# Moving stream items between the head and the levels of a delta-rule round

**Trace summary.** How to read it: one execution, slowest core, us unless ns; L and a number is a source line. 1 busy time by engine, 2 the same in 40 slices (tenths; PEclk the granted TensorE clock), 3 DMA queues, 4 the chain that set the end, 5 groups by cost and what they waited for, 6 DMA issues and landing times. The chain is left out here.

```text
span 4754.6 us, 89274 instructions
## 1 busy us (share of the span) xinstructions
PE 4164.6 (88%) x31444; PEld 3297.0 (69%) x31444; DVE 3279.5 (69%) x7394; ACT 2680.5 (56%) x5359; POOL 881.3 (19%) x715
## 2 busy tenths in 40 slices
PE   2699999999999999999999999999999999797994
PEld 1477777777777777777777777777777777685773
DVE  5877777777777777777777777777777777642111
ACT  2566666666666666666666666666666666522220
POOL 3111111111111111111111111111111111121003
PEclk8799999999999999999999999999999999998997
DMA  4000100010001100010001000100010001153222
GB/s 136 5 13 13 20 13 11 12 20 14 13 13 19 15 13 12 11 21 14 13 12 20 12 12 13 20 14 12 12 19 14 13 13 20 35 175 100 79 90 84
DMA packets 496328, 138.81 MB, mean 29 GB/s; under 512 B 419873, under 2 KB 480801, under 8 KB 495361
## 3 DMA queue, kind: packets, MB, share of 16 engines
q1 hardware_dynamic: 484992, 114.09, 11.7%
q0 software_dynamic: 4608, 12.59, 0.8%
q10 hardware_dynamic: 6272, 6.29, 0.4%
HBM read 76.17 MB, written 56.32 MB: 28 GB/s over the span
## 5 line engine op out<-in xcount | busy, mean ns | idle before, releaser
L855 DVE SCALAR_TENSOR_TENSOR cv<-raw,cw,cv 128x512 f32<-128x512 f32 x1386 | 1132.8, 822 | 34.1 <-ACT cv L740 1.4
L568 PE MATMUL pj<-xnT,w_h 128*128 128x512 f32 x1848 | 882.9, 607 | 120.0 <-ACT cv L740 105.5
L739 ACT COPY raw<-pj 128x512 f32<-128x512 f32 x462 | 273.9, 593 | 756.9 <-PE pj L568 756.8
L568 PEld LDWEIGHTS pj<-xnT,w_h 128*128 128x128 f32 x1848 | 320.9, 190 | 416.1 <-issue 254.1
L1021 DVE SCALAR_TENSOR_TENSOR xs<-tb,sm,xs 96x128 f32<-96x128 f32 x512 | 138.0, 339 | 549.6 <-PE tb L665 549.6
L752 ACT ACTIVATE xs<-pj,sm 96x128 f32<-96x128 f32 x1024 | 287.4, 364 | 196.1 <-PE pj L572 196.1
L1049 POOL TENSOR_TENSOR edx<-edx,qmask 96x512 f32<-96x512 f32 x66 | 83.6, 1267 | 1512.5 <-ACT edx L725 1483.5
L748 ACT ACTIVATE kd<-pj,sm 96x128 f32<-96x128 f32 x1024 | 288.1, 364 | 87.8 <-PE pj L572 87.8
L740 ACT ACTIVATE cv<-pj,cw 128x512 f32<-128x512 f32 x462 | 317.5, 687 | 0.0
L568 PE MATMUL pj<-xnT,w_g 128*128 128x512 f32 x256 | 187.0, 872 | 114.8 <-ACT edx L725 114.8
L1061 POOL TENSOR_TENSOR og<-rt,gate 128x512 f32<-128x512 f32 x65 | 104.4, 1607 | 975.1 <-ACT cv L740 713.2
(11 more groups left out here) (282 smaller groups left out, 9205.8 us busy)
## 6 DMA issues: line engine op xcount, KB each, us to landing
o_dram<-og SPq DMA_DIRECT2D x64, 256.0 KB, 3.5
o_in<-o_dram SPq DMA_DIRECT2D x64, 256.0 KB, 4.9
zd_dram<-zl SPq DMA_DIRECT2D x65, 144.0 KB, 2.2
ud_dram<-up SPq DMA_DIRECT2D x520, 9.0 KB
zt<-zd_dram SPq DMA_DIRECT2D x520, 9.0 KB
w1s<-in_L_ffn_w SPq DMA_DIRECT2D x8, 1024.0 KB, 6.4
w2s<-in_L_ffn_w SPq DMA_DIRECT2D x8, 1024.0 KB, 9.9
w_h<-in_w_heads SPq DMA_DIRECT2D x9, 896.0 KB, 5.0
```

What stands on the lines that cost most here:

```text
L568: mm = pe.matmul(bank, w, src, start=(h2 == 0), stop=(h2 == KD_ - 1))
L739: act.copy(raw[:, tile, :, CS - 1:], bank)
L855: dve.scalar_tensor_tensor(out=cv[:, tile, :, :], in0=raw[:, tile, :, i:i + C], scalar=cw[:, tile, i:i + 1], in1=cv[:, tile, :, :], op0=AL ...
```

**Timings so far.**

| | before |
|---|---|
| median of three runs | 4763.12 us (4759.19 to 4767.49) |
| the profiled execution | 4759.15 us |
| its span | 4754.6 us |
| TensorE matmul busy (PE) | 4164.6 us, 88% |
| TensorE weight load busy (PEld) | 3297.0 us, 69% |
| VectorE busy (DVE) | 3279.5 us, 69% |
| ScalarE busy (ACT) | 2680.5 us, 56% |
| GpSimd busy (POOL) | 881.3 us, 19% |
| mean granted TensorE clock | 0.961 of full speed |

**Task.**

```python
q = _short_conv(x @ Wq, conv_q)   # 4 taps, then silu; k and v likewise, 3 of each per token
beta = 2.0 * sigmoid(x @ Wb); g = -exp(A_log) * softplus(x @ Wa + dt_bias)
q = _l2norm(q) * d ** (-0.5); k = _l2norm(k)
def step(S, inp):
    qt, kt, vt, bt, gt = inp
    S = S * exp(gt)
    for i in range(nh):                       # nh = 3
        kS = einsum('bhd,bhde->bhe', k_i, S)
        S = S + b_i * (k_i (v_i - kS))
    return S, einsum('bhd,bhde->bhe', qt, S)
...
o = o * rsqrt(mean(o * o) + 1e-05) * rms_weight
o = o * silu(x @ Wg)
```

**Modification.** The order of the stream changes, and one wait is added. PRE has four items instead of six: the projections 0, 1, 2 and one set of V transposes. Level 0 has projections 3 and 4 with V transposes 1 and 2. The decay products `d` and `s` go from level 2 (and its slot behind) into the first slot of level 1. The second slot of level 1 has the last V transposes, the first K transposes and projection 5. Level 2 has the other three sets of K transposes, projection 6 and the gate. ScalarE walks the same list, and VectorE and the DMA queue find their items by it. The added wait holds the outputs until every item of the round has been evicted.

```diff
 ORDER = [4, 5, 6, 0, 1, 2, 3]
-PRE = [("c", 0), ("c", 1), ("vn", 0), ("c", 2), ("vn", 1), ("c", 3)]
-SLOTS = [([("c", 4), ("vn", 2)], [("vn", 3), ("kn", 0)]),
-         ([("c", 5), ("kn", 1)], [("kn", 2), ("c", 6)]),
-         ([("kn", 3), ("d", 0)], [("s", 0), ("g", 0)])]
+PRE = [("c", 0), ("c", 1), ("vn", 0), ("c", 2)]
+SLOTS = [([("c", 3), ("vn", 1)], [("c", 4), ("vn", 2)]),
+         ([("d", 0), ("s", 0)], [("vn", 3), ("kn", 0), ("c", 5)]),
+         ([("kn", 1), ("kn", 2)], [("c", 6), ("kn", 3), ("g", 0)])]
 STREAM = PRE + [s for a, b in SLOTS for s in a + b]
...
                     mm.then_inc(S["su"], 1)
 
+                pe.wait_ge(S["item_out"], base + NS)
                 outputs(0)
                 outputs(1)
                 updates(0)
```

**Effect.** The kernel now needs 8.9% more time.

| | before | after |
|---|---|---|
| median | 4761.15 us (4 runs) | 5187.18 us (4 runs, 5185.43 to 5188.57) |
| ratio to before | | 1.0892, 95% interval 1.0873 to 1.0911 |
| span of the profiled execution | 4754.6 us | 5184.0 us |
| mean granted TensorE clock | 0.961 | 0.915 |

The change costs 426 us, 6.7 us for each of the 64 rounds: well outside the predicted range.

A forecast was written before the change was run, and what follows sets the result against it. TensorE is the busy engine, but VectorE sets its pace ahead of L648. A 0.65 us gain, less 1.4 us of bank waits and 1.0 us of clock, loses 1.75 us a round, 112 us over 64 rounds: 4875 us, range 4735 to 4965.

The forecast's parts named there:

- VectorE sets the start of that product: Level 0 second product (L648): VectorE works without a gap to the mask at L1002, so L648 starts when it did.
- a shorter head only lengthens TensorE's wait: Ahead of the level 0 second product: TensorE's wait grows from 1.70 us to about 4.2 us.
- the clock would fall there: In front of the level 0 second product: a wait of over 4 us brings the granted clock down, costing 1.0 us.
- the gate would stop waiting for the decay exponentials and run at full clock: Late in the round: the gate's 1.79 us wait and its 3.37 us run instead of 1.95 us both go, 3.2 us.
- the clock term: Level 0 second product: of the 1.4 us that the low clock cost the gate, 1.0 us a round counted as lost.
- 2.55 us of work moved behind the wait: Level 0: a projection and V transposes taken out of the head move behind the wait, onto the path, 2.55 us.
- new bank waits: Projection 5 behind the last V transposes' eviction, the gate behind projection 6's eviction: an estimated 0.7 us each.
- 1.8 us at the gate: Gate projection, late in the round: its 1.79 us wait for the decay exponentials should go, with the decay product a level earlier.
- The strongest rival: Clock holds through the longer wait, neither bank delays TensorE: only 0.65 us gained, about 4721 us; faster given chance 0.22.

**Why the prediction failed in size.**

**The main cause.** The change shortened what TensorE does ahead of the second product of level 0, while VectorE, which that product waits for, kept its pace. TensorE's wait grew from 1.70 to 4.37 us in the rounds shown, and from 1.4 to 4.3 us in the mean; the granted clock fell from 1.00 to 0.50 (from 2.4 to 1.2 GHz), and it stayed low for about 10 us of every round. Filling the wait with repeated projections, all else as changed, took 5187 us to 4951 us, and the half clock from 10.7 to 2.2 us a round; lengthening the same wait in the old kernel by one idle VectorE operation took 4760 us to 5172 us, of which the delay itself is only 160 us. So the longer wait is shown to bring the clock down, both ways.

**The split of the 426 us.** The old kernel's rounds without half clock take 60.52 us, its mean round 61.58 us: the clock cost it 1.06 us a round. The changed order, in those rounds of the kernel with the filled wait that had no half clock, takes 63.61 us, and the mean round of the changed kernel 68.26 us: its clock costs 4.65 us. So of 6.7 us a round about 3.6 us are the clock (230 us over 64 rounds) and 3.1 us the order (198 us). The changed kernel itself has no round without half clock, so this split leans on the kernel with the filled wait.

**What held.** The prediction said that VectorE sets the start of that product, so that a shorter head only lengthens TensorE's wait, to about 4.2 us. The time from the end of a round to that product is 20.06 us before and after, and the wait is 4.37 us. The prediction also said that the clock would fall there, and that the gate would stop waiting for the decay exponentials and run at full clock (0.83 us of wait instead of 1.79, 1.98 us of work instead of 3.37, in the rounds shown). Slower was the likeliest of its three outcomes.

**The step that failed first: the size of the clock term.** The prediction counted 1.4 us given back at the gate and 1.0 us lost in level 0, a net gain of 0.4 us. Measured is a net loss of 3.6 us. The price was taken from the gate, where the old kernel's low clock lasted 3.4 us in most rounds. In level 0 it lasts 10.2 us: the second product there (32 instructions of 48 columns) took 5.15 us instead of the 2.75 us of the kernel with the filled wait, and projection 4 with a set of V transposes behind it 4.2 us instead of 2.2. The gate's own loss was smaller than counted as well: 1.4 us in 42 of 63 rounds, not in all.

**The second: the order.** At full clock the prediction's terms come to 2.15 us (2.55 us of work moved behind the wait, 1.4 us of new bank waits, less 1.8 us at the gate); measured is 3.1 us. The two bank waits came as foreseen, 0.78 and 0.83 us instead of 0.7 each. Missing was the wait of the last V transposes for the decay exponentials, 0.65 us. And the gate's 1.8 us was no pure gain: at full clock the old level 2, from its second product to the state products, took 5.58 us with that wait in it, and the new one takes 6.64 us, as projection 6 and a set of K transposes now stand there. The two errors, 4.0 and 0.95 us a round, come to about 315 us over 64 rounds, near the 312 us from 4875 to 5187 us.

**The strongest rival.** A faster kernel, through a clock that holds and no wait for the two banks, did not come: the clock fell and both of these waits came. And by the rounds with no half clock (63.61 us in the kernel with the filled wait, 60.52 us in the old one) this order would be slower at full clock too.

**Which part of the change pays.** The move of the decay products alone, with the old head and level 0 and the added wait kept, took 4699 us, 1.2% less than before (ratio 0.9877, 0.9841 to 0.9913). By the difference to 5187 us, the shorter head, with the items that it pushes into later slots, costs 488 us, more than the whole loss of 426 us; it was not run without the decay move.

**The added wait on the outputs** shows no cost in the trace: TensorE goes from the product of L675 to the outputs of L684 without a gap, some 6 us after ScalarE ended the gate. It was not taken out for a run, since the last K transposes now end later and need that order.

**What stays open.** With the changed levels 1 and 2, the old head and its old wait (at most 1.72 us) but an empty slot behind the second product of level 0, the clock still fell for 17 to 24 us in 32 of 63 rounds (5032 us). Putting the same two items back into the head in the other order, with a wait of 2.53 us, gave such a fall in 60 of 63 rounds (5325 us). With the decay products alone moved, the old wait and the old slot behind, it fell in 30 of 63 rounds, but in 26 of them for 3.4 or 6.8 us only (4699 us); the old kernel has 3 falls there. So in this kernel the wait isn't the only thing that brings the clock down, and what TensorE runs behind it goes with how long the clock stays down. Which property of that work matters, and why the old kernel's clock mostly holds there, was not isolated.

**What to carry to other kernels.**

Before work is taken out of the stretch ahead of a wait, ask which engine ends that wait. If another engine does, the removed work only lengthens the wait and has to be done behind it; here that work had also been keeping TensorE busy, and its clock up. Price a longer TensorE wait by the rows of what runs behind it, at half clock, and not by the loss that another wait of the kernel shows; here about 3 us more of idle time a round went with a net 3.6 us lost to the clock. And time the parts of a change one by one: the decay move here is worth 1.2% by itself.

**What the runs showed of the hardware.**

The granted clock can stay at one half through more than 20 us in which TensorE shows no idle time at all. With the old items back in the head and the slot behind the second product of level 0 empty (the run of 5325 us), 16.8 us of two successive windows of one round are 100% busy at 0.50; the work is the level products, the transposes between levels, the decay products and, at the end, a set each of V and K transposes. The clock was back at 1.00 as those last transposes ended, before the next projection began; such a spell takes 20.5 to 23.9 us in 60 of 63 rounds.

The traces hold only the levels 1.00 and 0.50, and the values between them are windows that span a change. The Trainium skill, page "TensorE: Matmul & The Clock Gate", section "Part 1: The HAM clock gate", says the same: the clock has two levels, half rate is the state at rest, and "activity releases the throttle". By that, work put into a wait can be worth its cost, and the runs agree: two more passes of one projection in each round gained 236 us. In the stretch of 20 us above, though, TensorE was active without a break and the half rate stayed; there the measurement decides.
